# A two-layer graph kernel: the window of a chunk's sums, 64 columns in place of 80

### What does this kernel compute?

```python
dst = (12500 * uniform(200000) ** 2.0).astype(int32)     # then sorted, src permuted with it

# layer 0
h   = relu(layernorm(x))
agg = segment_sum(edge_feat @ weight_edge + h[src], dst)
x   = x + relu((agg * clip(deg, 1) ** -0.5) @ weight + bias)
# layer 1
h   = relu(layernorm(x))
x   = x + relu(segment_sum((h @ W)[row] * norm[:, None], col) + b)   # with self loops
```

### What does the change do?

The window goes from 80 to 64 columns, and the number of extra stretches of a chunk becomes the span shifted right by 6 (it was the span divided by 80). Since the tile `SS` becomes smaller, three small set-up rows that lay in it move into `work`, which is now allocated earlier.

```diff
-    W = 80
+    W = 64
...
+        work = sb("work", [P, 4 * G * P])
         ident = sb("ident", [P, P])
...
-        work = sb("work", [P, 4 * G * P])
...
-        packed_row = pre[0:1, 512:512 + NCH].bitcast(i32)
+        packed_row = work[0:1, 2688:2688 + NCH].bitcast(i32)
...
-        hoff, hone, hones = SXr[:, 0:RN], SXr[:, 272:288], work[0:1, 3400:3400 + P]
+        hoff, hone, hones = hline[:, RN:2 * RN], work[0:1, 1720:1736], work[0:1, 3400:3400 + P]
...
-                link(nc.vector.tensor_scalar(extra, span, 4, None, ALU.arith_shift_right))
-                link(nc.vector.tensor_scalar(span, extra, 205.0, None, ALU.mult))
-                link(nc.vector.tensor_scalar(extra, span, 10, None, ALU.arith_shift_right))
+                link(nc.vector.tensor_scalar(extra, span, 6, None, ALU.arith_shift_right))
```

### What does the profiler show before the change?

How to read it: one execution, slowest core, us unless ns; L and a number is a source line. 1 busy time by engine, 2 the same in 40 slices (tenths; PEclk the granted TensorE clock), 3 DMA queues, 4 the chain that set the end, 5 groups by cost and what they waited for, 6 DMA issues and landing times.

```text
span 3235.6 us, 59003 instructions
## 1 busy us (share of the span) xinstructions
PE 2130.5 (66%) x12737; PEld 1823.3 (56%) x12738; DVE 1613.0 (50%) x5775; ACT 788.2 (24%) x2328; POOL 2390.4 (74%) x2533
## 2 busy tenths in 40 slices
PE   1477888898896666666745767677776644444444
PEld 0466677777786666666643446456654634434433
DVE  6567654466443343433436766766677333333233
ACT  3511122212221111111103544444444100000000
POOL 6777777777777777777747777777777777777776
PEclk9777667756776666656657879888898655555555
DMA  6333456644563433434322224245543422222222
GB/s 182 104 109 105 113 148 169 166 131 131 160 165 104 118 103 104 113 104 110 105 65 54 53 61 126 77 117 133 133 116 85 128 64 75 70 70 76 64 75 61
DMA packets 458587, 343.60 MB, mean 106 GB/s; under 512 B 134845, under 2 KB 415241, under 8 KB 458261
## 3 DMA queue, kind: packets, MB, share of 16 engines
q0 software_dynamic: 79616, 163.02, 19.2%
q1 hardware_dynamic: 313803, 143.57, 16.7%
q10 hardware_dynamic: 64842, 33.67, 3.6%
HBM read 314.38 MB, written 25.67 MB: 105 GB/s over the span
## 4 chain that ended last, share of the span: by engine, by line
POOL 30%; PE 29%; issue 20%; DVE 10%; DVEq 6%; DMA 3%; ACT 1%; POOLq 0%; ACTq 0%
POOL ring L602 29%; PE bank L1491 12%; PE bank L1598 7%; PE bank L1579 7%; DVEq L1375 2%; DVE work L1307 1%; DVE agg L1035 1%; DMA ring<-h_table,idx 1%; DVE SS L1027 1%; DVE work L1305 1%; DMA ring<-g_table,idx 1%; DVE win_a L1323 1%; DVE agg L1314 1%; PE bank L1523 1%; ACT agg L825 1%
## 5 line engine op out<-in xcount | busy, mean ns | idle before, releaser
L602 POOL DMA_INDIRECT ring<-g_table,idx x1244 | 1177.8, 947 | 406.8 <-issue 370.6
L602 POOL DMA_INDIRECT ring<-h_table,idx x1204 | 1143.4, 950 | 394.0 <-issue 349.4
L1491 PE MATMUL bank<-SS,ring 128*128 128x80 f32 x4976 | 988.5, 351 | 608.6 <-DMA ring<-g_table,idx 397.2
L1491 PEld LDWEIGHTS bank<-SS,ring 128*128 128x128 f32 x4976 | 938.5, 265 | 728.7 <-issue 548.4
L1035 DVE TENSOR_TENSOR agg<-agg,bank 128x80 f32 (+1 forms) x933 | 191.9, 234 | 1084.3 <-PE bank L1491 1048.8
L1579 PE MATMUL bank<-work,agg 128*128 128x490 bf16 x984 | 306.7, 438 | 189.1 <-DVE work L1305 111.3
L825 ACT ACTIVATE agg<-agg 128x128 bf16<-128x128 bf16 x984 | 314.6, 390 | 339.9 <-DVE agg L1314 280.8
L1323 DVE TENSOR_TENSOR win_a<-win_a,bank 128x490 f32 x544 | 359.5, 661 | 71.5 <-PE bank L1579 68.4
L1027 DVE TENSOR_SCALAR SS<-bank,dst_tab,w_tab 128x80 f32<-128x80 f32 x1248 | 363.8, 353 | 17.3 <-DVE work L1138 10.9
L725 ACT ACTIVATE es<-ef 128x256 f32<-128x256 f32 x390 | 160.6, 412 | 774.9 <-DVE agg L1035 715.0
L1491 PE MATMUL bank<-SS,es 128*66 128x80 f32 x2488 | 328.9, 292 | 5.3 <-ACT es L727 5.3
(11 more groups left out here) (203 smaller groups left out, 1363.7 us busy)
## 6 DMA issues: line engine op xcount, KB each, us to landing
ef<-in_edge_attr SPq DMA_DIRECT2D x390, 128.0 KB
work<-h_table SPq DMA_DIRECT2D x114, 320.0 KB
work<-g_table SPq DMA_DIRECT2D x114, 320.0 KB, 4.3
ring<-g_table,idx POOLq DMA_INDIRECT x1244
ring<-h_table,idx POOLq DMA_INDIRECT x1204
x_table<-work ACTq DMA_DIRECT2D x14, 448.0 KB, 3.3
g_table<-work ACTq DMA_DIRECT2D x14, 448.0 KB, 3.0
work<-x_table ACTq DMA_DIRECT2D x14, 448.0 KB
```

Source lines behind the costliest of these rows:

```text
L602: pool.indirect_dma_start(ring[0:rows, u, k * D:(k + 1) * D], None, table[:, :], bass.IndirectOffsetOnAxis(ap=idx[0:rows, par, u, k:k + 1] ...
L1491: last = mm(to, left, tiles[0:rows, k, :], start=(k == 0), stop=(k == K - 1))
```

### How long did it take before?

| | before |
|---|---|
| time, median of 3 runs (lowest to highest) | 3241.82 us (3236.91 to 3242.38) |
| profiled execution: time, span | 3237.48 us, 3235.6 us |
| granted TensorE clock, mean of the span | 0.697 |
| TensorE matmul busy | 2130.5 us (66%) |
| VectorE busy | 1613.0 us (50%) |
| ScalarE busy | 788.2 us (24%) |
| GpSimd busy | 2390.4 us (74%) |

### What was predicted before the run?

GpSimd's gathers were taken to pace the kernel, a chunk of four lasting 5 us. Costs of 15 us less a gain of 7 made it about 8 us slower: 3249 us, range 3228 to 3266.

### Did it help?

The kernel now needs 0.51% more time.

The changed kernel takes 3257.73 us (median of 6 runs, 3255.61 to 3259.79), beside 3241.66 us for the kernel before on the same chip (3236.91 to 3246.08). The ratio is 1.0051, with a 95% interval of 1.0038 to 1.0064: about 16 us slower. The profiled execution took 3255.61 us (span 3253.6 us).

A forecast was written before the change was run, and what follows sets the result against it.

The forecast's parts named there:

- The count and place of the extras: Both layers: seven or eight extra stretches a layer, all among the last thirty chunks, about four in the last ten.
- The price of one: Layer 0: an extra costs four one-hots (1.4 us), 16 matmuls (3.2 us) and handshakes, 6 to 7 us in series.
- The lag at the end of layer 0: Layer 0's last stretch: four extras in 50 us overrun TensorE's slack by about 12 us, delaying layer 1's table.
- 3 us for layer 1's extras: End of layer 1: extras cost 3 us, with half of TensorE idle there.
- The gain: Layer 0, some 60 flush chunks: narrower sums shorten the gathers' waits for adds, saving 5 to 9 us.
- 46 us in which the gathers wait for the adds: GpSimd's gathers wait 46 us for line 1035's adds, mostly between 400 and 960 us, in layer 0's flushes.
- the estimated 10 ns: Layer 0's matmuls, 16 a chunk: 16 columns fewer save 5 to 10 ns each.

### Why was the prediction right in its direction, and which step failed?

Main cause: layer 0's eight extra stretches, which delay layer 1 by 10 to 12 us, in a kernel whose narrower sums gave nothing to pay for them and lost 3.6 us more in the first chunks. (An extra is a second sum of a chunk whose destinations span more than the window.) With 64 columns and no extras the kernel took 1.0011 of the time before; with the extras in layer 0 alone it took 1.0060, and with those of both layers 1.0051. With the extras, but 80 columns streamed by TensorE (16 of them zeros), it took 1.0000, though layer 1 was nearly as late there: from chunk 300 to layer 1's first gather it took 91.1 us, against 82.7 us before. Neither part is enough: the extras put into the kernel of 80 columns gave 1.0009.

**The count and place of the extras: right.** I had estimated seven or eight a layer, about four in the last ten chunks. The trace has eight, five of them in layer 0's last line.

**The price of one: about twice too high.** I had put 6 to 7 us in series, one-hots, matmuls and handshakes added up. From one chunk's add to the next, a chunk with an extra takes 5.2 to 5.8 us at the lower clock, one without 2.6, so an extra costs 2.6 to 3.2 us. At the upper clock, in the kernel of 80 columns with extras, it is 4.0 to 4.5 against 1.44 us, again 2.6 to 3.1.

**The lag at the end of layer 0: right in size, in part by luck.** I had put 12 us, by which four extras would overrun TensorE's slack. With 64 columns streamed in the last lines and extras, the stretch from chunk 300 to layer 1's first gather takes 92 to 95 us, without extras 81 to 83 us: about 12 us. Two errors in it cancel: an extra costs half of what I took, but the chunks between catch up at 2.6 us, where before some had come at 1.44 us. In the changed kernel's profile, the lag shows as a wait of 4.2 us for an index load at 1639 us, where there was none before, and as 6.6 us more in the wait for layer 1's table.

**3 us for layer 1's extras: not seen.** With extras in layer 0 alone the kernel was no faster (1.0060) than with both (1.0051).

**The gain: the step that failed.** I had written that narrower sums make TensorE and VectorE faster, and put 7 us for it, out of 46 us in which the gathers wait for the adds. Those 46 us were misread: about 0.31 us of idle time stands before any gather, as the first row of GpSimd's waits before says (total us, times, longest us), and that is in each of the 95 waits of the second.

```profile
POOL ring L602 <- issue: 732.7, 2387, 1.5
POOL ring L602 <- DVE agg L1035: 46.3, 95, 6.8
```

Some 17 us are left, and by the same reckoning 11 us between 400 and 960 us, where 29 of these waits make 19.6 us. VectorE did become faster (353 to 337 ns a one-hot), TensorE slower: 2227.1 us busy against 2130.5. A matmul of 16 columns fewer does save the estimated 10 ns at the same clock, as a chunk of 16 matmuls in catch-up takes 2.61 us against 2.77 us with the clock at 0.50. But with 80 columns the clock then rose and a chunk took 1.44 us; with 64 it did not rise. The first cost of that comes with the first ten chunks: with 80 columns they start at 2.8 us each and go on at 1.44 us, with 64 all are at 2.6 us, and the time from chunk 10's first gather to chunk 20's is 3.6 us longer in every profile with 64 streamed there. The hot and flush bodies, where I looked for the gain, keep TensorE busy as long as before (353.2 of the 400 us from 400 us on, against 352.9). So about 8 us were forecast, as 12 and 3 less 7. Some 16 were measured: the 12 came, the 3 of layer 1 did not, and in place of the 7 to be gained 3.6 us were lost. That the time, 3257.7 us, still lies in the range of 3228 to 3266 us owes to the width of the range.

The Trainium skill, page "TensorE: Matmul & The Clock Gate", section "Back-to-back issue gap", says that a matmul's spacing is set by its weight load and its streaming together; the 10 ns for 16 columns of a matmul that takes about 160 ns (2.61 us for 16) agree. The same page of the Trainium skill says in the section "Loop structure matters more than you think" that matmuls that stay back-to-back keep the clock up. The trace differs here: TensorE is busy in all of the 16 us from 1612 us on, and its clock is 0.50 throughout, so the measurement decides; with the clock up, as the Trainium skill has it, these chunks would have gone at no more than the 1.44 us measured with 80 columns (an estimate), in place of 2.61 us.

**What stays open.** The stretches of the profiles account for about 12 us at the end of layer 0 and 3.6 us with the first ten chunks. The runs point to a gain in the hot and flush bodies after all, but only where TensorE streams 80 columns into the narrow window. With 80 streamed in these bodies alone the kernel took 1.0031, and with 64 streamed everywhere and extras in layer 0 alone, on the same chip, 1.0060, with intervals apart. With 80 columns streamed everywhere but in layer 0's last 140 cold chunks, the kernel lost nothing (1.0006), though the end of layer 0 took 92 us.

The profiles agree if each is weighed by where its execution lies among the timed runs. The three kernels with narrow windows and 80 columns streamed in these bodies spent 763.5, 765.6 and 767.7 us there, in executions within about 2 us of their medians. Kernels that stream 64 there show as little (763.6, 765.4 and 769.7 us) only in executions 6 to 12 us faster than their medians. If these differences are put down to this stretch, it takes 772 to 780 us with 64 streamed, 773 to 780 us with windows of 80, and 763 to 766 us with 80 streamed into the narrow window. That is an estimate from timed runs and profiles, of a gain of roughly 10 us, about what the extras cost. Why 64 streamed columns forgo it is not shown: between 400 and 800 us the granted clock reads 0.68 or 0.69 in all of these kernels.

With 80 columns streamed in layer 0's last cold chunks alone the kernel was no faster (1.0054), though in its profile the end of layer 0 took 88 us in place of 93. Its profiled execution was the fastest of its five, and where the others lost time isn't known.

### What carries over to other kernels?

Before a matmul is made narrower to save time, look at the granted clock and at the pace of the sums where it rises: here the stream with fewer columns kept TensorE busy for longer (308 us in place of 277 between 1200 and 1600 us, at a mean clock of 0.55 in place of 0.63) and saved nothing. A rare slow path has the price of the place where it falls: the eight extras of layer 1 cost nothing that the runs show, the eight ahead of the change of layers some 12 us. When two parts of a change cost little by themselves, run all four combinations before a cause is named, and give the place of the loss a run of its own. And before one profile is compared with another, see where its execution lies among the timed runs: two profiles of the same changed kernel, on two chips, differed by 14 us.

### What did the runs show of the hardware?

- With 64 columns streamed, TensorE's clock stayed at 0.50 through 16 us in which the profile shows TensorE busy throughout; with 80 columns at the same place, 16 of them zeros, it rose to 1.00, and a chunk with an extra took 4.1 us where it had taken 5.6 us just before.
- The clock column can be wrong ahead of its first change: in the kernel with 64 columns and no extras it reads 1.00 from 104 to 128 us, while chunks go at 2.6 us, the pace of 0.50 later on.
- A gather's length, 944 or 947 ns in the median, differs between executions of one kernel; over layer 1's 1244 gathers the sum was 1183.0 us in the changed kernel's first profile, 5.2 us more than before, and layer 1 took 4 us less when that kernel was profiled again.
